# Two directly chained normalisations of a decoder's second layer, computed with one combined factor

**Profiler page.** The page is one execution under the profiler, slowest core; times in us unless marked ns, Lnnn a source line. Parts: engine busy times, 40 slices in busy tenths (PEclk is TensorE's granted clock), DMA queues, the critical chain, the costliest instruction groups (busy, mean ns, idle before and its releaser), DMA issues. The chain is left out here.

```text
span 1680.7 us, 31294 instructions
## 1 busy us (share of the span) xinstructions
PE 1385.4 (82%) x12955; PEld 736.0 (44%) x12955; DVE 697.9 (42%) x1736; ACT 678.8 (40%) x949; POOL 351.0 (21%) x414
## 2 busy tenths in 40 slices
PE   4897996787999149367899899899688889898998
PEld 1554553454654137342353344335442443353335
DVE  5637661645663301053662572300444733642102
ACT  1342453242455113035464665222334556563222
POOL 4409200706600430300161003000000450003000
PEclk9897998798999569779999999999879999899999
DMA  2000002000000711200000003000000000002000
GB/s 71 2 2 2 2 3 86 1 3 1 3 2 33 283 53 56 60 7 0 1 3 1 1 2 114 0 0 0 21 1 0 2 2 1 1 25 91 0 0 13
DMA packets 11676, 39.83 MB, mean 24 GB/s; under 512 B 2410, under 2 KB 4492, under 8 KB 10972
## 3 DMA queue, kind: packets, MB, share of 16 engines
q1 hardware_dynamic: 8972, 32.50, 5.4%
q0 software_dynamic: 2560, 5.25, 1.1%
HBM read 26.91 MB, written 10.83 MB: 22 GB/s over the span
## 5 line engine op out<-in xcount | busy, mean ns | idle before, releaser
L771 ACT ACTIVATE prob<-ps 128x1024 f32<-128x1024 f32 (+1 forms) x320 | 282.9, 936 | 319.0 <-PE ps L742 254.5
L677 DVE TENSOR_REDUCE negrows<-ps 128x2 f32<-128x512 f32 x384 | 244.8, 686 | 85.3 <-PE ps L903 47.8
L785 POOL TENSOR_TENSOR kept<-prob,const 128x256 f32<-128x256 f32 x128 | 89.0, 727 | 418.2 <-ACT prob L771 384.2
L824 PE MATMUL ps<-prob,const 128*32 128x256 f32 (+1 forms) x2560 | 159.0, 360 | 0.0
L824 PE MATMUL ps<-prob,v 128*32 128x256 f32 (+1 forms) x1792 | 112.9, 346 | 1.1 <-ACT prob L771 1.1
L613 POOL TENSOR_SCALAR rounded_qk<-ya,early 128x256 bf16<-128x256 f32 x64 | 61.0, 958 | 246.5 <-ACT ya L446 124.8
L824 PEld LDWEIGHTS ps<-prob,const 128*32 128x32 f32 x2560 | 76.8, 110 | 48.6 <-issue 13.4
L1697 PE MATMUL ps<-xn,early 128*128 128x512 f32 x192 | 93.3, 615 | 5.1 <-ACT q L1793 5.1
L374 ACT ACTIVATE sq<-ps 128x512 f32<-128x512 f32 x56 | 33.4, 597 | 153.8 <-PE ps L345 153.8
L658 PE MATMUL ps<-rounded_qk 32*128 32x256 bf16 (+1 forms) x768 | 72.8, 274 | 20.8 <-DVE negrows L671 12.3
L677 DVE TENSOR_REDUCE maxes<-ps 128x3 f32<-128x384 f32 x128 | 64.1, 551 | 35.5 <-PE ps L658 35.5
(11 more groups left out here) (287 smaller groups left out, 2314.0 us busy)
## 6 DMA issues: line engine op xcount, KB each, us to landing
early<-in_feed SPq DMA_DIRECT2D x2, 3072.0 KB, 11.9
slots<-k SPq DMA_DIRECT2D x2, 2160.0 KB
early<-in_moe SPq DMA_DIRECT2D x8, 512.0 KB, 11.6
late<-in_late SPq DMA_DIRECT2D x1, 3885.0 KB, 23.2
v<-x_kept SPq DMA_DIRECT2D x3, 512.0 KB, 9.0
early<-in_early SPq DMA_DIRECT2D x1, 1248.0 KB, 6.5
ya<-slots SPq DMA_DIRECT2D x4, 270.0 KB
yb<-slots SPq DMA_DIRECT2D x4, 270.0 KB
```

Of the source, the lines that this page charges most:

```text
L677: op = dve.tensor_reduce(to, src, AX.X, ALU.max, negate=True)
L771: act.activation(K.prob[:, slot(n, i), :, 0:w], K.ra_pair(part.name, "t", b, h)[:, :, 0:w], ACT.Exp, scale=scale).then_inc(*K.ra.free((par ...
L785: pool.tensor_tensor(K.kept[:, i, a, :, :], src, K.C("upper").unsqueeze(1).broadcast_to((P, 2, P)), ALU.mult).then_inc(*K.m.done("kept", p ...
L824: mm = pe.matmul(bank[32 * j:32 * j + 32, at + q0:at + q1], ones if at else value, moving, start=(first and step == 0), stop=(last and ste ...
```

**Starting point.**

| | before |
|---|---|
| time, median of 3 runs | 1679.08 us (1677.52 to 1681.87) |
| the profiled execution: its time, its span | 1682.35 us, 1680.7 us |
| TensorE matmul busy | 1385.4 us (82%) |
| VectorE busy | 697.9 us (42%) |
| ScalarE busy | 678.8 us (40%) |
| GpSimd busy | 351.0 us (21%) |
| mean granted TensorE clock | 0.924 |

**Task.**

```python
def _layernorm(x, axis=-1, eps=1e-05):
    m = jnp.mean(x, axis=axis, keepdims=True)
    v = jnp.var(x, axis=axis, keepdims=True)
    return (x - m) / jnp.sqrt(v + eps)

x = x + _L1_attn_ref(_layernorm(x), norm1_g, norm1_b, ...)
x = x + _L1_xattn_ref(_layernorm(x), ctx_512, ln1_g, ln1_b, ...)

def _L1_attn_ref(x, norm1_g, norm1_b, ...):
    h = layer_norm(x, norm1_g, norm1_b)       # (x - mu) * rsqrt(var + 1e-5) * g + b
    ...                                       # linear attention on h
    x = x + attn_out                          # the plain normalised x is used again
    ...
def _L1_xattn_ref(xx, ee, ln1_g, ln1_b, ...):
    x = _ln(xx, ln1_g, ln1_b)                 # only the second normalisation's output is used
    x = x + _mha(x, x, ...)                   # which normalises it once more
    ...
```

**Modification.** For both pairs the second normalisation's two matmuls, its Square and its own Ln and Exp are gone. With centred rows c and variance v the first output is c / sqrt(v + eps) and its own variance is v / (v + eps), so the second output is c / sqrt((1 + eps) v + eps^2). That factor is computed from the same variance bank by Ln with scale 1 + eps and bias eps^2, and Exp. In the first pair (`once`) the plain factor is computed as well, after both halves of the combined one, for the plain rows in ya; in the second pair it isn't.

```diff
--- before.py
+++ after.py
@@ -186,6 +186,7 @@
             return ctx.enter_context(nc.sbuf_tensor(name, shape, dt))
         self.m = marks
         self.vec = sb("vec", [P, NVEC])
+        self.eps_squared = sb("eps_squared", [P, 1])
         self.ccol, n = columns(CONSTS)
         self.const = sb("const", [P, n])
         self.bcol, n = columns([(x, P) for x in TO_BF16])
@@ -411,6 +412,49 @@
                               ALU.mult, ALU.add).then_inc(*K.m.done("affine", name, s))
 
 
+def twice_rstd_act(K, act, name, once):
+
+    for s in range(HALVES):
+        act.wait_ge(*K.ra.full(name, "v", s))
+        op = act.activation(K.sq[:, half(s)], K.ra.bank(name, "v", s), ACT.Ln, bias=K.eps_squared[:, :],
+                            scale=1.0 + EPS)
+        if once:
+            op.then_inc(*K.m.done("logs", name, s))
+            act.wait_ge(*K.m.since("logs", name, s))
+        else:
+            op.then_inc(*K.ra.free((name, "v", s)))
+            act.wait_ge(*K.ra.freed(name, "v", s))
+        act.activation(K.sq[:, half(s)], K.sq[:, half(s)], ACT.Exp, scale=-0.5).then_inc(
+            *K.m.done("rstd", name, "twice", s))
+    for s in range(HALVES) if once else ():
+        act.activation(K.k[:, 0, half(s)], K.ra.bank(name, "v", s), ACT.Ln, bias=K.V("eps")).then_inc(
+            *K.ra.free((name, "v", s)))
+        act.wait_ge(*K.ra.freed(name, "v", s))
+        act.activation(K.k[:, 0, half(s)], K.k[:, 0, half(s)], ACT.Exp, scale=-0.5).then_inc(
+            *K.m.done("rstd", name, s))
+
+
+def twice_norm_dve(K, dve, name, then, dst, g, b, once=None):
+
+    for s in range(HALVES):
+        dve.wait_ge(*K.m.since("rstd", name, "twice", s))
+        op = dve.tensor_tensor(dst[:, half(s)], K.rv.bank(name, "c", s), K.sq[:, half(s)], ALU.mult)
+        if once is None:
+            op.then_inc(*K.rv.free((name, "c", s)))
+            dve.wait_ge(*K.rv.freed(name, "c", s))
+        else:
+            op.then_inc(*K.m.done("affine", then, "plain", s))
+            dve.wait_ge(*K.m.since("affine", then, "plain", s))
+        dve.tensor_scalar(dst[:, half(s)], dst[:, half(s)], K.V(g), K.V(b), ALU.mult, ALU.add).then_inc(
+            *K.m.done("affine", then, s))
+    if once is None:
+        return
+    for s in range(HALVES):
+        dve.wait_ge(*K.m.since("rstd", name, s))
+        dve.tensor_tensor(once[:, half(s)], K.rv.bank(name, "c", s), K.k[:, 0, half(s)], ALU.mult).then_inc(
+            *K.rv.free((name, "c", s)))
+
+
 def normed(K, name):
     return lambda s: [K.rv.freed(name, "c", s)]
 
@@ -1877,13 +1921,11 @@
 def layer1_pe(K, pe):
     mixed_in_pe(K, pe)
     norm_pe(K, pe, "l3", K.xw, added(K, "moe"))
-    norm_pe(K, pe, "n1", K.ya, normed(K, "l3"))
     linear_pe(K, pe)
     norm_pe(K, pe, "n2", K.ya, added(K, "proj"))
     ffn_pe(K, pe, "fc", K.W1("fc1"), K.W1("fc2"), K.xn, affined(K, "n2"))
 
     norm_pe(K, pe, "l4", K.xw, summed(K, "linear"))
-    norm_pe(K, pe, "ln1", K.ya, normed(K, "l4"))
     norm_pe(K, pe, "a1x", K.ya, affined(K, "ln1"))
     a1_and_a2_pe(K, pe)
 
@@ -1893,13 +1935,13 @@
 
 def layer1_act(K, act):
     both_tables(act)
-    norm_act(K, act, "l3")
-    norm_act(K, act, "n1")
+    squares_act(K, act, "l3")
+    twice_rstd_act(K, act, "l3", True)
     linear_act(K, act)
     norm_act(K, act, "n2")
     ffn_act(K, act, "fc", "fc1_b")
-    norm_act(K, act, "l4")
-    norm_act(K, act, "ln1")
+    squares_act(K, act, "l4")
+    twice_rstd_act(K, act, "l4", False)
     norm_act(K, act, "a1x")
     a1_and_a2_act(K, act)
     norm_act(K, act, "l5")
@@ -1908,15 +1950,13 @@
 
 def layer1_dve(K, dve):
     residual_dve(K, dve, "moe", K.xw, K.x_next)
-    norm_dve(K, dve, "l3", K.ya)
-    norm_dve(K, dve, "n1", K.xn, affine=("n1_g", "n1_b"))
+    twice_norm_dve(K, dve, "l3", "n1", K.xn, "n1_g", "n1_b", once=K.ya)
     linear_dve(K, dve)
     norm_dve(K, dve, "n2", K.xn, affine=("n2_g", "n2_b"))
     residual_dve(K, dve, "fc_down", K.ya, K.ya, K.V("fc2_b"))
     add_dve(K, dve, "linear", K.xw, K.ya, added(K, "fc_down"))
 
-    norm_dve(K, dve, "l4", K.ya)
-    norm_dve(K, dve, "ln1", K.ya, affine=("ln1_g", "ln1_b"))
+    twice_norm_dve(K, dve, "l4", "ln1", K.ya, "ln1_g", "ln1_b")
     norm_dve(K, dve, "a1x", K.xn, affine=("a1_lnx_g", "a1_lnx_b"), second=(K.yb, "a1_lny_g", "a1_lny_b"))
     a1_and_a2_dve(K, dve)
     add_dve(K, dve, "cross", K.xw, K.ya, summed(K, "a2out"))
@@ -1978,6 +2018,7 @@
             def _(dve):
                 dve.memset(K.sq[:, 0:2 * P], 0.0).then_inc(*K.m.done("page_room"))
                 dve.memset(K.zeros[:, :], 0.0).then_inc(*K.m.done("setup", "zeros"))
+                dve.memset(K.eps_squared[:, :], EPS * EPS).then_inc(*K.m.done("setup", "eps_squared"))
                 dve.memset(K.shift[:, :, :], 0.0).then_inc(*K.m.done("setup", "shift"))
                 dve.wait_ge(*K.m.since("const_loaded", 0))
                 for name in TO_BF16:
```

**Forecast.** No engine was taken as the limit; the serial length of layer 1's two normalisations was the time. Two passes of 5.1 + 5.4 us save 21 us: 1679.1 - 21 = 1658 us, range 1652 to 1663.

**Effect.** New time over old: 0.9882, so faster.

| | before | with the change |
|---|---|---|
| time, median of 4 runs | 1678.57 us | 1661.3 us (1659.78 to 1666.21) |
| ratio to before, 95% interval | | 0.9882 (0.9861 to 0.9903) |
| the profiled execution: its time, its span | 1682.35, 1680.7 us | 1666.21, 1664.4 us |
| mean granted TensorE clock | 0.924 | 0.918 |

The account below looks back on a forecast made before the run.

Parts of the forecast that it names:

- the serial ladder: Layer 1's paired normalisations: center matmul through multiply, then all again, nothing else in flight, so its length is the time.
- The first pair's term: l3 and n1, up to the q activation: dropping the second normalisation's steps saves about 5.1 us a pass.
- ScalarE's added Ln and Exp: First pair, plain factor for the residual: 1.25 us per half, so the first ELU activation gains only 4.3 us.
- its wait for TensorE: At the q activation, after twelve short ScalarE-bound activations: the 0.78 us spent waiting for TensorE closes.
- The second pair's term: l4 and ln1, up to the next center matmul: 5.94 us less about 0.55 us for the affine, 5.4 us saved.
- the granted clock: TensorE's clock, averaging 0.924 with slices at 0.5 to 0.7: moved work may shift those stretches a few us either way.

**Why the prediction was right, and where its sizes were off.**

- The main cause, stated outright: the serial ladder was shortened by one climb in each pair, and nothing else was running beside it. The first pair's stage (from ScalarE's first Square of l3 to its q activation in the linear attention, the row that writes yb) went from 15.46 to 10.06 us, the second pair's (first Square of l4 to that of a1x) from 11.13 to 5.80 us in the first pass; in two passes that is 22.1 us. 1658 us was forecast, with a range of 1652 to 1663 us, and 1661.3 us measured.
- That it is waiting time and not TensorE work was tested. With as many matmuls put back behind the variance matmuls as the change had removed, 3.4 us of them in each of four places and waiting for nothing, the pairs' stages grew by 1.1 to 1.2 us of the 5.4 us that they had won. The kernel took 1666.03 us, 3.6 us more than the change on the same chip, and not the 13.7 us that the work adds up to.
- The first pair's term: 5.1 us a pass was forecast, 5.4 us measured. The prediction had ScalarE's added Ln and Exp for the residual's plain factor, 1.25 us for each half, hold back the first ELU activation, so that it gains 4.3 us. It did: the four Ln and Exp pairs filled the 4.97 us ahead of that activation, and counted from the first Square of l3 it went from 11.15 to 6.79 us, 4.4 us. The q activation then gained 1.0 us more: 0.8 us as its wait for TensorE closed, as forecast, and 0.2 us, which the forecast did not have, as the twelve short activations ahead of it stand closer together. With the first pair alone changed, the kernel was 15.3 us faster (12.1 to 18.5). Its two stages account for 10.7 us. The rest lies in code that was not edited, in an execution with a mean clock of 0.932 against 0.924; the largest part of it, 4.6 us in the profiled executions, between the first pair and l4.
- Those twelve activations of 0.38 us started 0.26 to 0.32 us apart in the kernel before, an overlap of 0.07 to 0.12 us. The Trainium skill, ScalarE: Activation LUTs, section "What ACT_TABLE_LOAD costs", states that back-to-back activations overlap by about 93 ns, and that trace agrees. With the change they start 0.26 to 0.27 us apart and the overlap grows from 0.11 to 0.22 us along the twelve, more than the section's figure.
- The second pair's term: 5.4 us a pass was forecast, the distance between two climbs less the affine that stays. 5.3 us was measured in the first pass and 6.0 us in the second, where the stage before had been 11.65 us at a clock of 0.95.
- The step that was mis-sized is the granted clock, which the prediction left as a blur of a few us either way with no term in the sum. It took back 4.0 us in one place: from the first Square of a1x, the third normalisation, to ScalarE's first copy of the projected keys out of PSUM, the two passes went from 7.79 and 8.59 us to 10.09 and 10.32 us, with the clock at 0.68 instead of 1.00 and 0.87. In the first pass those eleven matmul entries had run at 2.4 GHz before; now the clock falls to 1.2 GHz twice, right after TensorE has waited through Ln, Exp, multiply and affine, busy for 1.51 of 3.40 us. With two unused matmuls in each of these waits the clock stayed whole and the stage took 7.79 us again. The wait alone isn't the reason: before, TensorE waited 1.79 us ahead of the same two groups of matmuls, against 1.89 us with the change, and in the first pass the clock stayed at 1.00. With the second pair alone changed the kernel was only 5.6 us faster (2.2 to 8.9) by the ratio and 9.0 us by the medians, for 11.4 us won in its own two stages, of which 3.0 us went back in the a1x stages.
- The Trainium skill, TensorE: Matmul & The Clock Gate, section "Part 1: The HAM clock gate (the "warmup" mystery)", says that "the default state is throttled, and activity releases the throttle". The traces agree: in the same stage, 0.68 without the two unused matmuls in each wait and 1.00 with them.
- That the total came so close is in part luck. In the profiled executions the ladders gave 22.1 us where 21 us was forecast, and stages that no edit touches moved by -3.1, +4.0, +2.3 and +2.8 us. The forecast had none of these terms, and they partly cancel.
- A smaller loss comes with the second pair as well: the first attention of a pass, from the first key copy to the normalisation behind it, grew by 1.0 to 1.3 us without an edit. With the first pair alone changed it took 99.44 and 99.31 us, as before; with the second alone 100.33 and 100.87 us, and with the two unused matmuls it did not shrink (100.79 and 100.95 us). Each of the traces with the longer times has a stretch of halved clock in it, at 824 us in that of the change, which the kernel before lacks.
- What stays open: why the clock falls in those places with the second pair's change and not before it; no run removed the stretch in the attention. And filling the waits moved the whole kernel from a ratio of 0.988 to 0.987, which the runs can't tell apart.

**What to carry to other kernels.**

Where a second normalisation's factor follows by a formula from the first one's variance, compute both from it. Where nothing else fills the waits, the gain is nearly the whole climb, read as the distance between the same step's rows in two climbs, and what only a later consumer needs (the plain factor) goes behind what the next step waits for. Shortening work that keeps TensorE going between waits can cost some of the gain in the stage behind it: look at the granted clock there before and after.

**What the runs showed of the hardware.**

- The same code, the a1x normalisation up to the first key copy, took 7.79 us at a granted clock of 1.00, 8.59 us at 0.87 and 9.98 to 10.33 us at 0.67 to 0.68. Adding two unused matmuls to each wait made it 2.3 us shorter.
- The clock depends on more than the code near by: with two unused matmuls in the waits of the second pair and a1x, the first pair's stage took 11.84 us at a clock of 0.86 in one pass and 10.16 us at 0.99 in the other of the same execution, though no edit touches it.
- An f32 matmul of 128x512 appears as two entries of the trace, 0.43 us from one to the next. Four of them took 3.60 us, where a count of one entry each had given 1.72 us.
- Handing over between engines takes time: one normalisation of two halves, with its affine, is 5.94 us from one centring matmul to the next, while TensorE's eight entries for it are 3.4 us.
